# Softmax reciprocals turned by VectorE and spread by DMA, x and the context handed over by channel

## The edit

TensorE no longer transposes the spread reciprocals, x or the context. The reciprocals of a group are put in blocks, VectorE turns them with its own transpose, SyncE stores them to DRAM in four transfers and loads them back, broadcast over partitions, in two transfers (eight for the self-attention). The division by them stands five steps after the group's last score step. x and the context come from DRAM by channel as well, and GpSimd makes the high and the low part of each. Some units move by one step, and the ring of transposed probabilities has 10 slots in place of 12.

```diff
-    (0, "q0", -1), (1, "q1", -1), (3, "m3", -2), (4, "k2", -1), (8, "o2", -2), (9, "xT", 1), (11, "q2", -1),
-    (12, "qq", 1), (13, "q3", -1), (14, "kk", 1), (15, "k3", -1), (16, "v2", -1), (17, "xqT", -2), (19, "n1", 0),
-    (19, "vv", 1), (20, "v3", -1), (21, "ffn", -2), (21, "ctxT", 0), (23, "o1", 0), (24, "m0", -1), (24, "k0", 0),
-    (25, "k1", 0), (27, "m1", -1), (27, "v0", 0), (28, "v1", 0), (29, "x1T", 0), (30, "m2", -1),
+    (0, "q0", -1), (1, "q1", -1), (4, "k2", -1), (9, "o2", -2), (11, "q2", -1), (12, "qq", 1),
+    (13, "q3", -1), (14, "kk", 1), (15, "k3", -1), (16, "v2", -1), (18, "xqT", -2), (19, "vv", 1), (20, "v3", -1),
+    (21, "ffn", -2), (23, "o1", 0), (24, "k0", 0), (25, "k1", 0), (27, "v0", 0), (28, "v1", 0),
+    (29, "x1T", 0),
 ]
-GROUP_TURNED = {"n1": 8, "m0": 16, "m1": 20, "m2": 24, "m3": -4}
+DIVIDED = {21: 8, 25: 16, 29: 20, 1: -8, 5: -4}
...
-O2_STEPS = (5, 6, 7, 8)
+O2_STEPS = (6, 7, 8, 9)
-HEAD_SLOTS, COPY_SLOTS = 4, 12
+HEAD_SLOTS, COPY_SLOTS = 4, 10
...
+            def store_recip(i, first):
...
+                sp.wait_ge(recip_turned, out_use(i, first)[0] + 1)
+                rows = recip_dram[o].rearrange("h (q b r) -> b (h q) r", q=QT, r=32)
+                for m in range(4):
+                    sp.dma_start(rows[m, 0:2 * heads], recip_t[32 * m:32 * m + 2 * heads, o]).then_inc(recip_stored[k], 16)
+            def spread_recip(i, first):
...
+                sp.wait_ge(recip_stored[k], 64 * groups_done(i, first))
+                rows = recip_dram[o].rearrange("(a e) t -> a (e t)", e=2)
+                parts_of = P // (heads // 2)
+                for m in range(heads // 2):
+                    sp.dma_start(recip[m * parts_of:(m + 1) * parts_of, o], rows[m].partition_broadcast(parts_of)
+                                 ).then_inc(recip_loaded[k and 1 + o], 16)
...
             def body(i):
+                store_recip(i, -4)
...
+                spread_recip(i, -4)
                 if there(i + 1):
+                    store_parts(i, 0)
+                store_recip(i, 8)
+                if there(i + 1):
+                    store_parts(i, 1)
+                spread_recip(i, 8)
+                if there(i + 1):
+                    load_stack(i, 0)
+                    load_stack(i, 1)
+                store_recip(i, 16)
+                spread_recip(i, 16)
+                store_recip(i, 20)
+                spread_recip(i, 20)
...
+                store_recip(i, 24)
+                spread_recip(i, 24)
...
+            def split(halves, raw, loaded, steps, b):
+                wait_alone(pool, loaded, 16 * b + 16)
+                nc.gpsimd.tensor_copy(halves[0][:], raw[:]).then_inc(steps, 1)
+                wait_alone(pool, steps, 2 * b + 1)
+                nc.gpsimd.tensor_tensor(halves[1][:], raw[:], halves[0][:].bitcast(f32), ALU.subtract
+                                        ).then_inc(steps, 1)
...
                 if last:
                     done.then_inc(recip_h_ready, 1)
+                    dve.wait_ge(recip_h_ready, use + 1)
+                    nc.vector.transpose(recip_t[:, o], recip_h[:, o]).then_inc(recip_turned, 1)
+            def divide_values(i, first):
...
+                dve.wait_ge(recip_loaded[k and 1 + o], 16 * size // 2 * rounds)
+                dve.wait_ge(pv_done, head_of(i, group_of(first)[1] - 1)[3] + 1)
```

More of the change, by code:

```diff
@@ L102, in out_use, with kind_of, group_heads, groups_done @@
     return use, True, True
+def kind_of(t):
+    return 0 if t % STEPS < H else 1
+def group_heads(t):
+    return 16 if t % STEPS < H else 4
+def groups_done(i, first):
+    if first < 0:
+        i, first = i - 1, first + STEPS
+    return i + 1 if first < H else 4 * (i - 1) + (first - H) // 4 + 1
 def copy_slot(t):
-    t %= STEPS
-    return t % COPY_SLOTS if t < 24 else t % 8
+    return t % STEPS % COPY_SLOTS
 def slot_free(i, t):
@@ L164, in wait, with build @@
     engine.wait_ge(sem, value)
-def build(nc, x, ctx_in, w_attn, bqk, bqk_swapped, bv1, w_proj, b_proj, wq, bq, wk, bk, wv, bv, wo, bo,
+def build(nc, x, xT_in, cT_in, w_attn, bqk, bqk_swapped, bv1, w_proj, b_proj, wq, bq, wk, bk, wv, bv, wo, bo,
           wf, wf_scale, bf, ident_in, rel_in, mask_in, rope_in, rope_col_in, out):
@@ L218, in build @@
         x_in = sb("x_in", [P, QT, C])
-        c_in = sb("c_in", [P, QT, C])
+        xT_raw = sb("xT_raw", [P, KC, T])
+        cT_raw = sb("cT_raw", [P, KC, T])
         xT_hl = [sb(f"xT_{n}", [P, KC, T], f32r) for n in "hl"]
@@ L265, in build @@
         recip_h = sb("recip_h", [P, 2, QT * H])
+        recip_t = sb("recip_t", [P, 2, QT * H])
         recip = sb("recip", [P, 2, QT * T])
@@ L269, in build @@
         parts_dram = nc.dram_tensor("parts_dram", (2, 3, KC, P, T), bf16, kind="Internal").ap()
+        recip_dram = nc.dram_tensor("recip_dram", (2, H, T), f32, kind="Internal").ap()
         score_bank = [bank(f"score_bank{n}") for n in range(2)]
@@ L290, in build @@
         x_loaded = sem("x_loaded")
-        c_loaded = sem("c_loaded")
+        xT_loaded = sem("xT_loaded")
+        cT_loaded = sem("cT_loaded")
+        xT_split = sem("xT_split")
+        cT_split = sem("cT_split")
         parts_ready = sem("parts_ready")
@@ L297, in build @@
         resid3_ready = sem("resid3_ready")
-        xT_high = sem("xT_high")
         high_ready = sem("high_ready")
@@ L314, in build @@
         recip_h_ready = sem("recip_h_ready")
-        recip_ready = sem("recip_ready")
+        recip_turned = sem("recip_turned")
+        recip_stored = [sem(f"recip_stored{n}") for n in range(2)]
+        recip_loaded = [sem(f"recip_loaded{n}") for n in range(3)]
         out_taken = sem("out_taken")
@@ L351, in wait_taken, with wait_done @@
             wait_alone(engine, proj_taken[n], before + 1)
+        def wait_done(engine, i, what, back=0):
+            n, before = bank_use(i, what, back)
+            wait_alone(engine, proj_full[n], before + 1)
         def tiles(ap):
@@ L359, in _ @@
             sp.dma_start(ident[:], ident_in).then_inc(ident_loaded, 16)
+            sp.dma_start(xT_raw[:], tiles(xT_in[0])).then_inc(xT_loaded, 16)
             sp.dma_start(x_in[:], tiles(x[0])).then_inc(x_loaded, 16)
@@ L373, in _ @@
                     sp.dma_start(dst, src).then_inc(loaded, 16)
+            def store_recip(i, first):
+                if not head_of(i, first):
+                    return
+                o, k, heads = out_parity(first), kind_of(first), group_heads(first)
+                sp.wait_ge(recip_turned, out_use(i, first)[0] + 1)
+                rows = recip_dram[o].rearrange("h (q b r) -> b (h q) r", q=QT, r=32)
+                for m in range(4):
+                    sp.dma_start(rows[m, 0:2 * heads], recip_t[32 * m:32 * m + 2 * heads, o]).then_inc(recip_stored[k], 16)
@@ new lines, in store_parts, with load_stack @@
+            def store_parts(i, n):
+                b = i + 1
+                wait_alone(sp, parts_ready, PARTS * b + 3 * n + 3)
+                if there(i):
+                    wait_alone(sp, stacks_loaded, 16 * SLOTS * 2 * b)
+                sp.dma_start(parts_dram[n].rearrange("l c p t -> p (l c) t"),
+                             parts[:, n].rearrange("p l c t -> p (l c) t")).then_inc(parts_stored[n], 16)
+            def load_stack(i, n):
+                b = i + 1
+                st, order = ((q_st, Q_PARTS), (k_st, K_PARTS))[n]
+                wait_alone(sp, parts_stored[n], 16 * b + 16)
+                if there(i):
+                    sp.wait_ge(scores_ready, head_of(i, H - 1)[3] + 1)
+                for s in range(SLOTS):
+                    sp.dma_start(
+                        st[s * D1:(s + 1) * D1],
+                        parts_dram[n, order[s]].rearrange("c (h d) t -> d (c h) t", d=D1),
+                    ).then_inc(stacks_loaded, 16)
@@ L375, in body @@
             def body(i):
+                store_recip(i, -4)
                 if there(i + 1) and there(i):
-                    wait_taken(sp, i, "xT", back=1)
                     sp.wait_ge(resid1_ready, i + 1)
                     sp.dma_start(x_in[:], tiles(x[i + 1])).then_inc(x_loaded, 16)
+                if there(i + 2):
+                    wait_alone(sp, xT_split, 2 * (i + 1) + 2)
+                    sp.dma_start(xT_raw[:], tiles(xT_in[i + 2])).then_inc(xT_loaded, 16)
                 if there(i):
@@ L382, in body @@
                     if there(i - 1):
-                        wait_taken(sp, i, "ctxT", back=1)
-                    sp.dma_start(c_in[:], tiles(ctx_in[i])).then_inc(c_loaded, 16)
+                        wait_alone(sp, cT_split, 2 * (i - 1) + 2)
+                    sp.dma_start(cT_raw[:], tiles(cT_in[i])).then_inc(cT_loaded, 16)
+                spread_recip(i, -4)
                 if there(i + 1):
[L387 to L403, removed]
+                    store_parts(i, 0)
@@ L417, in _ @@
             nc.gpsimd.memset(minus_half[:], -0.5)
+            nc.gpsimd.memset(recip_h[:], 0.0)
```

(89 more changed lines are left out.)

## The program it belongs to

```python
att = softmax(mask(q @ k.T / 4));                    y = att @ v      # self-attention
x = layernorm(x + y @ W_proj + b_proj)
w = softmax(q2 @ k2.T / 8 + causal + slope * (i-j)); y = w @ v2       # x -> q2, ctx -> k2, v2
x = layernorm(x + y @ Wo + bo)
x_s = max(|x|, axis=-1) / 127; x_q = clip(round(x / x_s), -128, 127)
x = layernorm(x + (x_q @ weight_q.T) * x_s * weight_scale + bias)
```

## Where the time went without the edit

| what | value |
|---|---|
| time, median of 3 runs | 1130.27 us (1130.24 to 1131.0) |
| the profiled execution's own time | 1130.64 us |
| its span | 1128.8 us |
| TensorE busy | 1056.8 us, 94% of the span |
| VectorE busy | 825.3 us, 73% |
| ScalarE busy | 760.3 us, 67% |
| GpSimd busy | 227.9 us, 20% |
| TensorE's share of the chain that ended last | 88% |
| TensorE busy from 500 to 564 us | 63.63 of 64 us, granted clock 1.00 |
| VectorE busy from 500 to 564 us | 49.24 of 64 us |
| store of the output, 256 KB, issue to landing | 2.2 us (median) |
| load of x, 256 KB, issue to landing | 3.1 us (median) |
| load of k_st, 128 KB, issue to landing | 9.7 us (median) |

### Profiler output for the unedited kernel

One profiled execution on the slowest core, in us unless ns is written; L12 is line 12 of the kernel. 1 busy time (PEld: TensorE's weight loads), 2 busy tenths in 40 slices (PEclk: granted clock), 3 DMA queues, 4 the chain that ended last, 5 costly groups with the idle time before them and its releaser, 6 DMA issues.

```text
span 1128.8 us, 27198 instructions
## 1 busy us (share of the span) xinstructions
PE 1056.8 (94%) x8920; PEld 876.2 (78%) x8920; DVE 825.3 (73%) x3306; ACT 760.3 (67%) x2712; POOL 227.9 (20%) x294
## 2 busy tenths in 40 slices
PE   3479999999999999999999999999999999999983
PEld 2367788887878888887888888787888888787762
DVE  4545678778777878777777877877787787778483
ACT  3457767776766768676776777677677767667360
POOL 2030203131120313121130313113031311301111
PEclk9799999999999999999999999999999999999997
DMA  8761706225070703407060430607052250700000
GB/s 256 89 78 27 104 2 74 41 44 71 2 113 2 85 29 54 61 15 100 2 85 29 65 50 28 86 2 103 11 75 40 41 73 1 104 2 1 11 10 10
DMA packets 95482, 58.65 MB, mean 52 GB/s; under 512 B 5872, under 2 KB 94192, under 8 KB 95344
## 3 DMA queue, kind: packets, MB, share of 16 engines
q1 hardware_dynamic: 94912, 56.92, 33.5%
q10 hardware_dynamic: 432, 0.01, 0.0%
HBM read 40.13 MB, written 16.78 MB: 50 GB/s over the span
## 4 chain that ended last, share of the span: by engine, by line
PE 88%; DVE 6%; ACT 2%; DMA 1%; issue 1%; SPq 1%; POOL 0%; DVEq 0%; POOLq 0%; ACTq 0%
PE proj_bank L868 20%; PE probsT_bank L1002 15%; PE out_bank L1034 12%; PE proj_bank L876 10%; PE proj_bank L966 10%; PE score_bank L991 9%; PE proj_bank L922 4%; PE proj_bank L883 3%; PE score_bank L984 3%; DVE probsT L771 2%; DVE masked L733 1%; PE proj_bank L860 1%; DMA k_st<-parts_dram 1%; ACT probs L583 1%; SPq L400 0%
## 5 line engine op out<-in xcount | busy, mean ns | idle before, releaser
L583 ACT ACTIVATE probs<-masked,neg_max 128x128 f32<-128x128 f32 (+1 forms) x1024 | 457.3, 452 | 249.1 <-DVE neg_max L733 247.3
L771 DVE COPY probsT<-probsT_bank 128x384 f32<-128x384 f32 x512 | 259.7, 549 | 42.9 <-PE probsT_bank L1002 42.8
L733 DVE CUSTOM_DVE_ANT_0 masked<-score_bank,alibi 128x128 f32<-128x128 f32 (+1 forms) x512 | 154.9, 354 | 105.9 <-PE score_bank L991 97.4
L1002 PE MATMUL probsT_bank<-ident,probs 128*128 128x128 f32 x1536 | 218.7, 278 | 4.7 <-ACT probs L583 3.5
L733 DVE CUSTOM_DVE_ANT_0 masked<-score_bank,mask 128x128 f32<-128x128 f32 (+1 forms) x512 | 152.5, 355 | 73.2 <-PE score_bank L984 71.6
L1002 PEld LDWEIGHTS probsT_bank<-ident,probs 128*128 128x128 f32 x1536 | 174.0, 141 | 33.0 <-issue 16.2
L583 ACT ACTIVATION_READ_ACCUMULATOR probs<-masked,neg_max 128x1 f32 x1024 | 198.4, 194 | 0.0
L1034 PE MATMUL out_bank<-probsT,v 128*32 128x256 f32 (+3 forms) x2048 | 146.9, 334 | 9.0 <-DVE probsT L771 8.8
L1034 PEld LDWEIGHTS out_bank<-probsT,v 128*32 128x32 f32 (+1 forms) x2048 | 92.6, 124 | 66.8 <-DVE probsT L771 19.5
L436 POOL COPY recip<-recip_h 128x512 f32<-128x512 f32 x80 | 48.9, 611 | 403.3 <-DVE recip_h L752 394.9
L966 PE MATMUL proj_bank<-wo_s,y2T 128*128 128x256 f32 x512 | 120.2, 379 | 0.7 <-ACT recip L531 0.7
(11 more groups left out here) (111 smaller groups left out, 1944.8 us busy)
## 6 DMA issues: line engine op xcount, KB each, us to landing
parts_dram<-parts SPq DMA_DIRECT2D x32, 384.0 KB, 3.3
q_st<-parts_dram SPq DMA_DIRECT2D x96, 128.0 KB, 5.6
k_st<-parts_dram SPq DMA_DIRECT2D x96, 128.0 KB, 9.7
x_in<-in_x SPq DMA_DIRECT2D x16, 256.0 KB, 3.1
c_in<-in_ctx SPq DMA_DIRECT2D x16, 256.0 KB, 3.1
out<-y_out SPq DMA_DIRECT2D x16, 256.0 KB, 2.2
k<-in_wk SPq DMA_DIRECT2D x1, 1024.0 KB, 8.8
v<-in_wv SPq DMA_DIRECT2D x1, 1024.0 KB, 10.9
```

Of the source, the lines that this page charges most:

```text
L583: done = nc.scalar.activation(probs[:, t % HEAD_SLOTS, lo:hi], masked[:, t % 2, lo:hi], ACT.Exp, bias=neg_max[:, t % 2, q:q + 1], scale=-1 ...
L733: done = nc.vector.tensor_tensor_reduce(out=masked[:, t % 2, lo:hi], in0=score_bank[t % 2][:, lo:hi], in1=(mask1 if kind == 1 else alibi[: ...
L771: nc.vector.tensor_copy(probsT[:, copy_slot(t)], probsT_bank[t % 2][:, 0:SC]).then_inc(turned_copied, 1)
L1002: done = nc.tensor.transpose(probsT_bank[t % 2][:, c * P:(c + 1) * P], probs[:, t % HEAD_SLOTS, c * P:(c + 1) * P], ident[:])
```

## Timing with the edit

Slower: a run takes 7.7% more time than it did.

The changed kernel takes 1218.32 us (median of 4 runs, 1217.44 to 1219.05) against 1130.63 us, a ratio of 1.0773 (95% interval 1.0755 to 1.0792): 88 us slower. The profiled execution took 1219.05 us, its span is 1217.3 us.

The account below looks back on a forecast made before the run. The prediction took TensorE to bound the kernel, busy 63.63 of every 64 us. It summed 1130 - 53 + 60 + 7 = 1144 us, put the likeliest case a little lower at 1140 us, and gave a range of 1085 to 1164 us.

Parts of the forecast that it names:

- the store is held behind the stacked loads: First cross-attention group: its store, issued after loads that keep transfers busy to about 588.5 us, would land near 592 us.
- The length of the trip: First cross-attention group: inverted at 577.6 us, spread landing near 594 us, division due near 587 us, VectorE waiting about 7 us.
- The eight broadcasts of the self-attention's reciprocals: On SyncE's queue ahead of the stacked loads: they would delay these loads by some 2 us.
- TensorE's gap: At the wait for VectorE: TensorE would stand still about 4 us in each of 15 bodies, about 60 us.
- The allowance of 3 us for running on: While VectorE waits, TensorE could go on for some 3 us, net of what VectorE must catch up.
- The saving of 53 us: Seven groups of four transposes leave each body, 0.44 to 0.59 us a group: about 3.3 us a body, sixteen bodies.
- the drains: Where nothing hides the trip through DRAM: they would add about 7 us.

## Looking back

### Why the prediction was right on the side and wrong on the size

The main cause: the first cross-attention group's reciprocals make their trip through DRAM at the moment when the twelve stacked loads of the next batch fill the queue and the transfer engines. VectorE stands at that division, TensorE stands behind VectorE, and TensorE's clock halves. That meeting costs 118 us: with the stacked loads left out the changed kernel took 1100.5 us and with them 1218.3 us, while the kernel before took the same time without them as with them (1131.5 and 1131.4 us). It is the order and not the amount that does most of it: with the same transfers and only the loads put in three lots between the trips, the changed kernel took 1126.4 us.

- That the store is held behind the stacked loads, that VectorE waits there, and that this takes back more than the saving: right. The store's first packet moved 8.2 us after its issue, when the loads moved their last; with the loads left out it moved after 0.75 us. The forecast was 1140 us, on the slower side, and the measured 1218 us lies outside its range of 1085 to 1164 us.
- The length of the trip, forecast as a spread that lands 16 us after the inversion and a wait of 7 us on VectorE: undersized. The division came 20.2 us after it (646.9 less 626.7) and the wait was 9.4 us. The eight broadcasts of the self-attention's reciprocals, which stand ahead of the loads, took SyncE 4.55 us to issue, and the loads began 8.5 us after the self-attention inversion where they had begun 4.3 us after it; the forecast had allowed 2 us for that delay and got 4.2 us.
- TensorE's gap, forecast as 4 us a body, 60 us in all: mis-sized. It was 6.9 us in the body looked at and 6.1 us on average over the 14 bodies that have it, 86 us in all. The allowance of 3 us for running on was near (9.4 less 6.9 is 2.5 us); it was the wait that was too small.
- The step that was missing altogether: the gap itself slows what follows. After standing 6.9 us TensorE was granted 0.50 of its clock, 1.2 instead of 2.4 GHz, for the next 4 us and more. The matmul work, equal in number, was busy for 1037.6 us against 1003.7 us in the changed kernel without the stacked loads: 34 us. The kernel before could have told it: its clock was 1.00 in the steady part, but 0.50 from 1120 to 1129 us, where TensorE was busy for only 1.04 of 9 us. The Trainium skill, "TensorE: Matmul & The Clock Gate", section "What's actually happening", says that the clock has just these two levels and that idleness brings the lower one; the trace agrees, with 0.50 and 1.00 in the stretches that lie on one side of a change. Gap and clock together are 120 us, about the 118 us that the collision was measured to cost.
- The saving of 53 us less 7 us for the drains: oversized. The changed kernel without the loads gained 31 us, and its body 2.3 us (64.93 less 62.59) instead of 3.3; sixteen times that is 37 us, and the 6 us to the 31 us fit the 7 us of the drains, so it is the transposes that were priced too high. Not every transpose on the chain is worth its time. With only x and the context changed the gain was 7.8 us of the 14 us that their transposes take, since behind those of x TensorE waits for VectorE's copies of the turned probabilities in any case: its waits for these copies, 8.8 us in the kernel before, were 15.1 us there and 22.5 us with all the transposes gone.
- With the sizes put right the sum closes: 1130.6 - 31 + 86 + 34 = 1220 us against 1218.3 us.

What stays open is what a second queue is worth. With the first cross-attention group's six transfers issued from ScalarE's queue the kernel took 1164.0 us. In the bodies looked at, the store, issued 5.1 us sooner after the inversion and beside the first loads, moved its first packet 1.05 us after its issue and landed 5.5 us after its last one; behind all twelve loads on SyncE's queue it landed after 9.4 us, behind four of them after 4.3 us, and with no loads after 2.0 us. So the gain is issue time and place in the queue together, and no run parts them. The spread from ScalarE's queue took 7.6 us instead of 2.9 us, and its first packet waited 5.2 us, for a reason that no run shows. The Trainium skill, "DMA: Bandwidth & Descriptors", section "Queues, rings and completion order", says that within one queue descriptors are consumed in order and that between queues each engine takes turns; the packets of the two stores agree with it, and the late start of the spread is not explained by it. The Trainium skill, the same page, section "Issuing engines are not separate DMA queues", says that another issuing engine saves issue time alone; here issue time was part of the gain, and whether it was all of it is not shown.

### What to carry to other kernels

A small transfer that a computing engine waits for must be timed at its place in the queue: count what is issued ahead of it in the same program and what is then in flight, not its own 2 or 3 us. If it must share a queue with bulk loads, cut these into lots and put them between the small trips. And price a gap on TensorE at its length plus the slow stretch behind it: here 6.9 us cost 9.5 us.

### What the runs showed of the hardware that was not expected

- SyncE needs about as long to issue a small broadcast as a stacked load: eight broadcasts of 32 KB took 4.55 us of its time and six loads of 128 KB 2.82 us, 0.57 and 0.47 us each.
- The clock did not come back with the work: from 642 to 644 us TensorE did nothing and 1.00 was still granted, and from 649 to 653 us it was busy all the time and 0.50 was granted.
- The stacked loads, in packets of 512 bytes, kept the transfer engines at a share of 1.27 while moving only 112 GB/s; the spread, in packets of 2 KB and nearly alone from 644 to 646 us, moved 126 GB/s at a share of 0.38.
- A store of four times 1 KB stood 8.2 us behind the loads queued ahead of it and moved in 0.9 us.
